# A Mamba layer with a quantized FFN on eight cores: the head by chunks, four weight splits on another engine, an FFN that begins on high parts, and a result in two column halves

**Profile.** One profiled execution on the slowest core, in us unless ns is written; L12 is line 12 of the kernel. 1 busy time (PEld: TensorE's weight loads), 2 busy tenths in 40 slices (PEclk: granted clock), 3 DMA queues, 4 the chain that ended last, 5 costly groups with the idle time before them and its releaser, 6 DMA issues.

```text
span 451.6 us, 8835 instructions; the slowest of 8 cores (448.5 to 451.6 us)
## 1 busy us (share of the span) xinstructions
PE 427.9 (95%) x3005; PEld 245.8 (54%) x3052; DVE 373.9 (83%) x626; ACT 371.9 (82%) x600; POOL 365.9 (81%) x254
## 2 busy tenths in 40 slices
PE   5999999999999999999999998999999999899994
PEld 5764554555455545555555554555555554467671
DVE  3479998889678997898689779996987989967884
ACT  3699988989978999998988987899899989725340
POOL 5558669888988989997998989989998999943330
PEclk9799999999999999999999999999999999899999
DMA  7846855556673543665456744534563452163210
GB/s 206 226 144 187 200 146 145 163 167 209 188 219 111 180 151 130 202 197 160 151 186 167 221 150 150 193 138 142 186 198 128 140 186 97 48 216 121 97 48 24
DMA packets 24379, 71.34 MB, mean 158 GB/s; under 512 B 6147, under 2 KB 6957, under 8 KB 24336
## 3 DMA queue, kind: packets, MB, share of 16 engines
q1 hardware_dynamic: 24336, 70.78, 50.1%
HBM read 70.09 MB, written 0.67 MB: 157 GB/s over the span
## 4 chain that ended last, share of the span: by engine, by line
PE 68%; DVE 9%; POOL 7%; issue 7%; ACT 6%; DMA 1%; POOLq 0%; ACTq 0%; DVEq 0%; SPq 0%
PE bank L486 19%; PE bank L485 18%; PE bank L487 18%; PE bank L634 4%; POOL wr L2780 4%; DVE hid L1952 3%; PE bank L760 1%; ACT wr L1187 1%; PE bank L681 1%; DMA wst<-w_in 1%; PE bank L842 1%; DVE x2f L1999 1%; PE bank L609 1%; ACT hid L1216 1%; POOL mh L2787 1%
## 5 line engine op out<-in xcount | busy, mean ns | idle before, releaser
L2780 POOL TENSOR_TENSOR wr<-wst,wr 128x1024 bf16<-128x1024 f32 x104 | 224.3, 2173 | 15.2 <-ACT wr L1187 15.1
L1952 DVE SCALAR_TENSOR_TENSOR hid<-bank,cparam,hid 128x511 f32<-128x511 f32 (+2 forms) x192 | 141.3, 744 | 24.7 <-ACT hid L1216 21.8
L1187 ACT ACTIVATE wr<-wst 128x1024 bf16<-128x1024 f32 x104 | 108.1, 1050 | 5.0 <-PE bank L487 3.3
L486 PE MATMUL bank<-hT,wr 128*128 128x512 bf16 (+1 forms) x301 | 107.9, 362 | 2.4 <-DVE hid L1952 1.6
L485 PE MATMUL bank<-hT,wr 128*128 128x512 bf16 (+1 forms) x297 | 106.3, 362 | 1.6 <-DVE hid L1952 0.9
L487 PE MATMUL bank<-hT,wr 128*128 128x512 bf16 (+1 forms) x299 | 107.0, 362 | 0.2
L2796 POOL TENSOR_TENSOR x<-x2f,x 128x512 bf16<-128x512 f32 x48 | 57.3, 1196 | 14.2 <-ACT x L1288 14.2
L1216 ACT ACTIVATE hid<-bank,cparam 128x512 f32<-128x512 f32 x64 | 49.5, 773 | 14.6 <-PE bank L487 14.3
L485 PEld LDWEIGHTS bank<-hT,wr 128*128 128x128 bf16 x304 | 29.7, 98 | 34.5 <-DVE hid L1952 3.5
L487 PEld LDWEIGHTS bank<-hT,wr 128*128 128x128 bf16 x304 | 29.7, 98 | 32.1
L486 PEld LDWEIGHTS bank<-hT,wr 128*128 128x128 bf16 x304 | 29.7, 98 | 29.1
(11 more groups left out here) (284 smaller groups left out, 929.3 us busy)
## 6 DMA issues: line engine op xcount, KB each, us to landing
wst<-w_in SPq DMA_DIRECT2D x72, 512.0 KB, 4.2
wst<-w_out SPq DMA_DIRECT2D x32, 512.0 KB, 3.9
fst<-wgu SPq DMA_DIRECT2D x8, 512.0 KB, 6.0
wst<-wgu SPq DMA_DIRECT2D x6, 512.0 KB, 3.9
fw<-sgu SPq DMA_DIRECT2D x4, 512.0 KB, 8.4
wst<-wdn SPq DMA_DIRECT2D x4, 512.0 KB, 4.1
fst<-wdn SPq DMA_DIRECT2D x3, 512.0 KB, 4.5
hid<-x SPq DMA_DIRECT2D x4, 256.0 KB, 5.4
```

The lines of the kernel that those rows point to most:

```text
L486: pe.matmul(out_ap, a_hi, b_lo, start=False, stop=False)
L1187: act.activation(wr[:, 0, n % RS, :], wst[:, r % RW, :], ACT.Copy).then_inc(S["act_Wh"], 1)
L1952: dve.scalar_tensor_tensor(out=o, in0=src, scalar=cparam[:, g, i, 3 - d:4 - d], in1=o, op0=ALU.mult, op1=ALU.add).then_inc(S[("dve_tap1", ...
L2780: pool.tensor_tensor(wr[:, 1, n % RS, :], wst[:, RAW_AT["unit", n] % RW, :], wr[:, 0, n % RS, :], ALU.subtract).then_inc(S["pool_Wl"], 1)
```

**Starting point.**

- median of 3 runs (lowest to highest): 453.0 us (452.6 to 453.19)
- profiled execution: 453.44 us
- span of its slowest core (all cores): 451.6 us (448.5 to 451.6)
- mean granted TensorE clock of the cores: 0.986 to 0.999
- TensorE matmuls busy: 427.9 us (95%)
- VectorE / ScalarE / GpSimd busy: 373.9 (83%) / 371.9 (82%) / 365.9 (81%) us
- DMA: 71.34 MB, mean 158 GB/s
- chain that ended last: TensorE 68%, VectorE 9%, GpSimd 7%, issue 7%, ScalarE 6%

**Task.**

```python
h = x * rsqrt(mean(x * x, -1) + EPS) * norm_w
proj = einsum('bsd,od->bso', h, in_proj_w)            # gate 8192, hid 8192, B and C 8 x 128 each, dt 128
hBC = silu(causal_conv(hBC, conv_w, conv_b))
dt = softplus(dt + dt_bias); A = -exp(A_log)
M = einsum('bcihn,bcjhn->bcijh', C, B) * L            # L: decay inside a chunk
Y_diag = einsum('bcijh,bcjhp->bcihp', M, hid * dt)
Y_off = einsum('bclhn,bchpn,bhcl->bclhp', C, prev_states, exp(A_cs))
yg = (Y_diag + Y_off + Dp * hid) * silu(gate)
y = yg * rsqrt(mean over each of 8 groups) * gnorm_w
x1 = layernorm(x + x + einsum('bsd,od->bso', y, out_proj_w))
w = (int_weights - zeros) * scales                    # groups of 128 rows, for gate, up and down
out = layernorm(x1 + (silu(x1 @ w_gate) * (x1 @ w_up)) @ w_down)
```

**Change tried.**

- Head: the load of x's first chunk is issued ahead of the norm weight's. The norm weight comes as one row on one partition and is spread by one matmul with a row of ones (before: four transposes). On GpSimd the inverse root of the first chunk comes before the triangle constants, and the first unit's low part before the roots of chunks 2 and 3. On VectorE chunk 2 is normed before the mean square of chunk 3. TensorE takes the chunks' low parts (`first_lo`) chunk by chunk and has more `keep_going` in other places.
- The low parts of FFN units 0 to 3 are made by GpSimd, not by VectorE, inside the periods of groups 0 to 5.
- FFN: `gate_up(0)` becomes `gate_up_high`, which needs the high part of x1 alone, then the group sums of x1, then `gate_up_low`. `down(2)` goes behind `gate_up(5)`.
- The last group's `y_channels(g7, 0)` has 18 `keep_going` matmuls in front of it.
- Result: each `down` works in two column halves with a bank each; the sum with x1, the statistics, the last scaling and the store go by halves.
- The calls of all four compute engines are reordered in all periods; the diff shows only the head, the end and the places named here.

```diff
 RAW_AT = {x: r for r, x in enumerate(RAW)}
-LO_ON_DVE = [f < NE or f in (6, 8, 10, 12, 14, 16, 18, 20) for f in range(NFU)]
+LO_ON_DVE = [f in (6, 8, 10, 12, 14, 16, 18, 20) for f in range(NFU)]
...
-    nw = sb("nw", [P, KD])
+    nw = sb("nw", [1, D])
+    one = sb("one", [1, P])
...
-                sp.dma_start(nw[:, :], norm_w).then_inc(S["ld_nw"], 16)
+                sp.dma_start(nw[0:1, :], norm_w.rearrange("p k -> (p k)").rearrange("(o n) -> o n", o=1)).then_inc(S["ld_nw"], 16)
...
+            load_x(0)
             load_norm()
-            load_x(0)
             load_x(1)
...
-            sp.wait_ge(S["dve_out"], 1)
-            sp.dma_start(out, yout[:, :]).then_inc(S["st_y"], 16)
-            sp.wait_ge(S["st_y"], 16)
+            for i, cs in enumerate([slice(0, D // 2), slice(D // 2, D)]):
+                sp.wait_ge(S["dve_out"], i + 1)
+                sp.dma_start(out[:, cs], yout[:, cs]).then_inc(S["st_y"], 16)
+            sp.wait_ge(S["st_y"], 32)
...
-            def first_lo(n):
+            def first_lo(c):
+                cs = slice(c * P, (c + 1) * P)
                 pe.wait_ge(S["pool_Wl"], 1)
-                w = wr[:, 1, 0, n * KD * P:(n + 1) * KD * P].rearrange("p (k o) -> p k o", k=KD)
-                for k in range(KD):
-                    mm = pe.matmul(banks[n][:, :], w[:, k, :], hT[:, 0, k, :], start=False, stop=(k == KD - 1))
-                mm.then_inc(S["pe_proj"], 1)
+                for n in range(2):
+                    w = wr[:, 1, 0, n * KD * P:(n + 1) * KD * P].rearrange("p (k o) -> p k o", k=KD)
+                    for k in range(KD):
+                        mm = pe.matmul(banks[n][:, cs], w[:, k, :], hT[:, 0, k, cs], start=False, stop=(c == CH - 1 and k == KD - 1))
+                    if c == CH - 1:
+                        mm.then_inc(S["pe_proj"], 1)
             def norm_rows():
                 pe.wait_ge(S["ld_nw"], 16)
                 pe.wait_ge(S["pool_ident"], 1)
-                for k in range(KD):
-                    mm = pe.transpose(banks[2][:, k * P:(k + 1) * P], nw[:, k:k + 1].to_broadcast([P, P]), ident[:, :])
+                pe.wait_ge(S["dve_fill"], 2)
+                mm = pe.matmul(banks[2][:, :], one[0:1, :], nw[0:1, :].rearrange("o (p k) -> o k p", k=KD), start=True, stop=True)
                 mm.then_inc(S["pe_nw"], 1)
             def item(g, i):
...
+                bank_ready("y", half, g)
+                if g == G - 1 and half == 0:
+                    keep_going(token_bank("y", half), 18)
                 pe.wait_ge(S["dve_yg"], 2 * g + half + 1)
-                bank_ready("y", half, g)
                 for i in range(NB // 2):
...
+            def gate_up_blocks():
+                for f in range(2):
+                    w = ffn_slots[FFN_UNITS.index(("gu", 0, f))][0]
+                    for u in range(2):
+                        yield f, u, w, bP[0][:, (2 * f + u) * P:(2 * f + u + 1) * P]
+            def gate_up_high():
+                pe.wait_ge(S["dve_dqh"], 2 * (WITH_SUMS[0] - NE))
+                pe.wait_ge(S["act_x1"], 1)
+                for f, u, w, o in gate_up_blocks():
+                    if u == 0:
+                        ffn_ready(FFN_UNITS.index(("gu", 0, f)))
+                    for k in range(KD):
+                        ws, ks = slice((u * KD + k) * P, (u * KD + k + 1) * P), slice(k * P, (k + 1) * P)
+                        pe.matmul(o, w[:, 0, ws], x1T[:, 0, ks], start=(f == u == k == 0), stop=False)
+                        pe.matmul(o, w[:, 1, ws], x1T[:, 0, ks], start=False, stop=False)
+            def gate_up_low():
+                pe.wait_ge(S["dve_x1l"], 1)
+                for f, u, w, o in gate_up_blocks():
+                    for k in range(KD):
+                        ws, ks = slice((u * KD + k) * P, (u * KD + k + 1) * P), slice(k * P, (k + 1) * P)
+                        pe.matmul(o, w[:, 0, ws], x1T[:, 1, ks], start=False, stop=False)
+                pe.wait_ge(S["act_xg"], 1)
+                pe.wait_ge(S["dve_xg"], 1)
+                pe.wait_ge(S["ld_zsum"], 16 * 6)
+                for f, u, w, o in gate_up_blocks():
+                    cols = u * FI + f * P
+                    mm = pe.matmul(o, zsg[:, cols:cols + P], xg[:, 0, :], start=False, stop=(f == u == 1))
+                    if u == 1:
+                        mm.then_inc(S["pe_gu"], 1)
             def gate_up(d):
-                if d == 0:
-                    pe.wait_ge(S["dve_dqh"], 2 * (WITH_SUMS[0] - NE))
                 if d >= 2:
                     pe.wait_ge(S["act_sg"], d - 1)
                     pe.wait_ge(S["dve_hv"], d - 1)
...
-                for f in range(2):
-                    fs, ws = slice(f * P, (f + 1) * P), slice(f * D, (f + 1) * D)
-                    mm = three(bA[:, :], hf[:, 0, d % 2, fs], hf[:, 1, d % 2, fs], w[:, 0, ws], w[:, 1, ws],
-                               first=(d == 0 and f == 0), last=False)
-                if d == ND - 1:
-                    pe.wait_ge(S["act_xg"], 2)
-                    pe.wait_ge(S["dve_xg"], 2)
-                    mm = pe.matmul(bA[:, :], xg[:, 1, :], zsd, start=False, stop=True)
-                mm.then_inc(S["pe_dn"], 1)
+                for half in range(2):
+                    o = (bT_[0] if half else bA)[:, 0:D // 2]
+                    for f in range(2):
+                        fs, ws = slice(f * P, (f + 1) * P), slice(f * D + half * D // 2, f * D + (half + 1) * D // 2)
+                        mm = three(o, hf[:, 0, d % 2, fs], hf[:, 1, d % 2, fs], w[:, 0, ws], w[:, 1, ws],
+                                   first=(d == 0 and f == 0), last=False)
+                    if d == ND - 1:
+                        if half == 0:
+                            pe.wait_ge(S["act_xg"], 2)
+                            pe.wait_ge(S["dve_xg"], 2)
+                        mm = pe.matmul(o, xg[:, 1, :], zsd[:, half * D // 2:(half + 1) * D // 2], start=False, stop=True)
+                        mm.then_inc(S["pe_dn"], 1)
+                if d < ND - 1:
+                    mm.then_inc(S["pe_dn"], 1)
             def x1_sums():
...
-            keep_going(banks[3], 17)
+            keep_going(banks[3], 24)
             norm_rows()
-            keep_going(banks[3], 17)
+            keep_going(banks[3], 16)
             x_channels(0)
+            keep_going(banks[3], 6)
             x_channels(1)
-            keep_going(banks[3], 20)
+            keep_going(banks[3], 30)
             first_hi(0)
             first_hi(1)
-            x_channels(2)
-            x_channels(3)
-            first_hi(2)
-            first_hi(3)
+            keep_going(banks[3], 14)
             first_lo(0)
             first_lo(1)
+            x_channels(2)
+            first_hi(2)
+            first_lo(2)
+            x_channels(3)
+            keep_going(banks[3], 8)
+            first_hi(3)
+            steps(0)
+            first_lo(3)
+            steps(1)
             item(0, 2)
-            steps(0)
-            steps(1)
             steps(2)
             steps(3)
             item(0, 3)
...
             project_out(g7, 3)
             scale_rows(10)
             scale_rows(11)
-            keep_going(bA, 34)
+            keep_going(bA, 30)
             x1_transposed()
-            keep_going(bA, 22)
+            keep_going(bA, 10)
+            gate_up_high()
             x1_sums()
-            gate_up(0)
+            gate_up_low()
             scale_rows(12)
             gate_up(1)
+            gate_up(2)
             scale_rows(13)
-            gate_up(2)
+            down(0)
             scale_rows(14)
-            down(0)
             scale_rows(15)
+            scale_rows(16)
             down(1)
-            scale_rows(16)
+            scale_rows(17)
             gate_up(3)
-            scale_rows(17)
-            down(2)
             scale_rows(18)
             gate_up(4)
             scale_rows(19)
             gate_up(5)
             scale_rows(20)
+            down(2)
             down(3)
             gate_up(6)
             down(4)
...
+            dve.memset(one[0:1, :], 1.0).then_inc(S["dve_fill"], 1)
...
-                dve.wait_ge(S["pe_dn"], ND)
-                dve.tensor_tensor(yout[:, :], bA[:, :], acc[:, :], ALU.add).then_inc(S["dve_fin"], 1)
-                dve.wait_ge(S["dve_fin"], 1)
-                dve.bn_stats(stat[:, :], yout[:, :]).then_inc(S["dve_fin"], 1)
-                dve.wait_ge(S["dve_fin"], 2)
+                parts = [slice(0, D // 2), slice(D // 2, D)]
+                for i, cs in enumerate(parts):
+                    dve.wait_ge(S["pe_dn"], ND + i)
+                    dve.tensor_tensor(yout[:, cs], (bT_[0] if i else bA)[:, 0:D // 2], acc[:, cs], ALU.add).then_inc(S["dve_fin"], 1)
+                    dve.wait_ge(S["dve_fin"], 2 * i + 1)
+                    dve.bn_stats(stat[:, 6 * i:6 * i + 6], yout[:, cs]).then_inc(S["dve_fin"], 1)
+                dve.wait_ge(S["dve_fin"], 4)
```

(322 more changed lines are left out.)

1035 lines of the change are left out of this document (482 added, 553 removed).

**After the run.** Run time stayed within half a per cent, down by 0.24%.

| | before | after |
|---|---|---|
| median of 12 runs | 453.16 us | 452.15 us |
| ratio of after to before, 95% interval | | 0.9976 (0.9967 to 0.9986) |
| span of the slowest core (all cores) in the profile | 451.6 (448.5 to 451.6) | 450.5 (447.3 to 450.5) us |
| TensorE / GpSimd busy, page | 427.9 / 365.9 us | 433.9 / 371.5 us |

The change gains 0.24%, about 1.1 us, where 4.0 us were forecast. Two of the 12 executions of each kernel ran at a lower granted clock and took 503 to 532 us; the medians include them, the ratio does not.

The account below looks back on a forecast made before the run. The prediction took TensorE to bound the kernel, with matmuls busy for 427.9 of 451.6 us. Its terms, -2.3 - 0.8 - 0.9 - 0.4 + 0.4, summed to -4.0, so 449.0 us, with a range of 446.0 to 452.3.

Parts of the forecast that it names:

- Head: Start of the kernel: first chunk's inverse root about 1 us earlier, more filler saving some 1.3 us at half clock; -2.3 us.
- Middle: Steady periods: four splits of 2.17 us go to GpSimd, VectorE gets about 5 us back; with the new order +0.4 us.
- GpSimd's 8.7 us: Steady periods, case against: TensorE waits for GpSimd's added work; 457 us if all shows, about 454.5 if two thirds; slower 0.11.
- Fillers at the last y: End of the last group: 18 fillers save part of the time matmuls lose at a low clock; -0.8 us.
- FFN start: Start of the FFN: high-part matmuls replace about half of 22 fillers taking 1.39 us while x1 is split; -0.9 us.
- Result in halves: After the last matmul: about half of sum and statistics, 0.69 us each, hides behind the second column half; -0.4 us.

**Why the prediction was wrong.**

The change made the kernel faster by 1.1 us (453.16 to 452.15 us, ratio 0.9976), and 4.0 us were forecast. The main cause is a loss that was in no term of the sum: the prediction allowed +0.4 us for the moved splits and the new order of the calls together. The new order put GpSimd's split of FFN unit 7 directly behind the inverse root of the layernorm (before, it stood ahead of it), so the split starts 0.07 us ahead of VectorE's norming of x1 and holds it up: 2.34 us instead of 0.55. It lies where TensorE has only fillers to do, between the last group and the FFN, and TensorE stood still for 1.6 us. With one wait that lets the split start behind the norming, the changed kernel took 449.91 us, 2.3 us less by the ratios (0.9926 against 0.9976). Such a lock between the two engines is stated by the Trainium skill in "SBUF — State Buffer", section "Who interferes with whom": a `tensor_scalar` in a 2-port mode, or an instruction of VectorE with two inputs in SBUF beside one of GpSimd that reads SBUF, needs ports that GpSimd uses too, and whoever issues first has them for the whole instruction. The traces agree: the norming ends 0.3 us after the split does, VectorE's splits and low parts, with two SBUF inputs, stretch beside GpSimd's, and its instructions on PSUM banks keep their time (0.75 us for a convolution step inside and outside them). No trace names the mode of the norming; the last scaling, the same operation, takes 0.54 us for 512 columns and 0.41 for 256, which is 0.13 for 256 more, where a sum that reads a PSUM bank takes 0.69 and 0.42.

Step by step:

- **Head, -2.3 us: wrong.** The forecast was that an earlier root of the first chunk of x and a full clock would shorten the head. The root did come 1.2 us earlier, and the clock in the head was full. But the first matmul of `item(0, 3)`, the first call with the same work ahead of it, came at 26.26 us instead of 25.67 (medians of eight cores; on the slowest core of each profile it came about 0.4 us earlier), and the changed kernel with the old order and fillers of the head took 451.93 us, the same as with the new. The step that failed took the first chunk and the clock for the head's length. VectorE's new list has the low part of chunk 2 ahead of the norming of chunk 3, which starts at 17.02 us on the slowest core, whereas in the kernel before both last chunks were normed by 14.68 us. On each of the eight cores of the changed kernel `item(0, 3)` starts 8.5 us after that norming ends, so it is the last chunk that sets this time. With the old head the clock was full too, on all eight cores, and its 0.9 us at `item(0, 3)` were gone by the last group's output sum (394.71 against 394.68 us).
- **Middle, +0.4 us: wrong in sign.** GpSimd's 8.7 us were priced as the cost, and VectorE's 5 us as relief of an engine that is not the bottleneck. On core 4, which has no stretch at half clock there in either kernel, TensorE takes 371.71 us from `item(0, 3)` to the last output sum before the change and 368.48 after it, 3.2 us less. Part of that relief was in how long a split can be held: in the kernel before, one that takes 1.22 us alone took 3.19 us beside GpSimd's, the convolution behind it came late, and TensorE stood still for 1.32 us. With nothing but the four splits moved to GpSimd the kernel before took 451.24 us, ratio 0.9961, 1.8 us less; a core without such a stretch won 1.1 us between the same two points, and 1.0 us came behind the last scaling, where nothing had been changed, so the trace puts about 1.1 us down to the four splits. GpSimd then held TensorE up once, for 2.0 us. That the sum of the head, the fillers and the middle (-2.7) is close to the 2.6 us won by the last output sum is chance.
- **Fillers at the last y, -0.8 us: right in mechanism, too small.** Without them the changed kernel took 454.61 us, ratio 1.0031 against 0.9976, so they are worth 2.5 us there: six cores of eight fell to half clock at that place instead of two in the kernel before, and a core that fell took 1.6 us longer. The price had been read from the kernel before, where only two cores fell. Part of the 2.5 us may lie in the FFN, where all eight cores fell instead of three.
- **FFN start, -0.9 us: right in size by luck, and given back.** The term was half of the 1.39 us of the fillers, which is 0.7, not 0.9. From the normed x1 to the last matmul a core takes 42.0 us in both kernels. In the changed one the low parts of hidden blocks 0 and 1 took 2.50 us instead of 0.75 beside a split of GpSimd, and TensorE waited 0.85 us for them. With two more waits of GpSimd this stretch took 41.1 us and the kernel 448.74 us.
- **Result in halves, -0.4 us: nearly right.** From the last matmul to the end of the last scaling it is 2.77 us instead of 3.07, 0.3 less on every core. The 0.7 us that core 4 wins from its last matmul to its end (6.69 to 5.96 us) hold 0.4 of the store's landing, which differs by as much between the cores of the changed kernel.

A second loss is in no term either. In the changed kernel's profile three of the eight cores pass stretches at half clock inside the FFN, where no core of the kernel before does: two of them take 43.6 us from the normed x1 to the last matmul and the third, with two such stretches, 45.0, against 42.0 on the other five. The slowest core sets the time, and it is that third one, at 450.5 us; the five without a stretch end at 447.3 to 448.2. The kernel before had its stretches in the head and at the last group, and its slowest core passed both. So part of what a full clock won there was lost again in the FFN; no run removes this loss, and what would keep the clock up there is open.

So a gain of the forecast size was there, from other sources than named, and it was lost mainly at two meetings of VectorE with GpSimd: with the three waits the kernel is 4.4 us below the one before (ratio 0.9903). That this is near the forecast 4.0 is chance, as the head's 2.3 us are not in it. What the new order of the periods is worth by itself was not run.

**What to carry to other kernels.**

Where two engines can hold each other up, price a moved instruction by whom it meets, not by its own length. List VectorE's instructions on the critical path that work in SBUF alone, look at what GpSimd starts just ahead of each, and let GpSimd's long work wait for the short instruction, not the other way round. A gain on the first item of a pipeline's head counts only at the point where old and new lists rejoin; read the time there, and once more at the pipeline's end, since 0.9 us at that point were gone there. Look at the granted clock of every core and not of one, because the slowest core sets the time. Before the whole difference is put down to an edit, compare a part that the edit leaves alone; here the landing of the last store differed by 1 us. And an engine that is not the bottleneck can still be relieved with profit, when one of its instructions is held for longer than the slack behind it.

**What the runs showed of the hardware.**

- A VectorE split of 1.22 us that started 0.05 us behind an instruction of GpSimd was held through that one and the next, which came without a pause, and took 4.28 us. So the instruction that had waited longer did not go first here.
- GpSimd, busy for 57 to 58 of 60 us, took four more splits of 2.16 us, and the kernel lost nothing by it: with these alone moved it took 451.24 us against 452.99.
- The granted clock fell on some cores and not on others that ran the same program in the same profile: 18 matmuls on ones, 1.2 us of work, decided whether six cores or none ran at 1.2 GHz in part of ten microseconds.
